# Decoder layer on eight cores: the second quantisation's rounding by an 8-bit store and a ScalarE copy

## The chip, the cores and the metric

The kernel runs on all 8 cores of one Trainium2 chip. Each core computes one of eight sequences with the same weights; no data passes between cores. The time is that of the slowest core in device microseconds, as a median of runs.

## What is computed

A pre-norm decoder layer on x of shape 8 x 256 x 256: self-attention by a hyperbolic distance, cross-attention on a context of 77 tokens, and a feed-forward part. The feed-forward part is what matters here: two linear layers with ternary weights and activations quantised to 8 bits for each token, and between them a convolution of three taps and SiLU.

```python
def act_quant(x):
    scale = 127.0 / jnp.clip(jnp.max(jnp.abs(x), axis=-1, keepdims=True), 1e-05)
    return jnp.clip(jnp.round(x * scale), -128, 127) / scale
...
h = bit_linear(x, w1)
h = depthwise_conv1d(h.transpose(0, 2, 1), conv_w, conv_b)
h = h.transpose(0, 2, 1)
h = jax.nn.silu(h)
return bit_linear(h, w2)
```

The second `bit_linear` quantises h (256 tokens, 1024 features): for each token the largest absolute value over all features gives the scale, each value is multiplied by it and rounded to an integer, and the matrix product with w2 is taken over these integers.

## The kernel before

Each engine has its program written by hand, with semaphores between them, and every instruction runs in the order in which it stands. Features lie on the 128 partitions, so h is Y, 8 chunks of [128 features x 256 tokens]; they are worked on in four **pairs** of chunks, i = 0 to 3, each 128 x 512.

The end of the program runs so. ScalarE applies SiLU to the pairs in the order 0, 2, 3, 1 (`SILU_ORDER`). TensorE transposes each pair into PSUM (L532), and VectorE takes the largest absolute value over features from there (L762). After the fourth, VectorE joins the maxima (L766), clips (L768) and takes the reciprocal (L770), which is one number for each token, on the partitions. TensorE spreads it along the free axis of all partitions by four small matmuls (L485, `pe_zrow`): a first copy in the PSUM bank `pB[1]`, a second in `pB[2]`.

Then the **second quantisation**, around which the change lies. VectorE scales pairs 0, 3 and 2 from Y by the row in `pB[1]` (`scale_y`, L774) into YZ, in f32. ScalarE copies the second row from PSUM to SBUF (`act_row`, L949), and GpSimd scales pair 1 with that (L774 too), since it works on SBUF alone. Rounding is by adding and subtracting ROUND = 1.5 x 2^23: VectorE does both in one pass that writes bf16 into ZQ (`dve_zq`, L782) for pairs 0, 2 and 1, and ScalarE does it for pair 3 in two passes (`act_zq`, L961 and L963), with the constants read as a bias from the tiles `plus_round` and `minus_round`. Last, TensorE multiplies ZQ by W2 in bf16 (`pe_f`, L546), 4 matmuls for each pair and 16 in all, pairs in the order 0, 2, 3, 1 (`ZQ_ORDER`), two accumulators in PSUM, one for each half of the tokens. In the last pair the two matmuls of the first token half come first. VectorE then scales each half and adds the residual (`dve_out`, L788), and SyncE and ScalarE issue the two output transfers (L991). Dummy matmuls (`pe_warm`, L262) stand at several places of TensorE's program, two of them between L485 and L546.

In the trace the tile names are those of the memory under them: Y and YZ are parts of S, ZQ is a part of U, `zrow` a part of E, OUT is Z.

Of the kernel before, what the change touches and what calls it, by code (L numbers as in the profile page):

```python
# [19 lines left out]
ALU = mybir.AluOpType  # L20
ACT = mybir.ActivationFunctionType
AX = mybir.AxisListType
F32 = mybir.dt.float32
BF16 = mybir.dt.bfloat16

NCORES = 8
P = 128
T, D = 256, 256
# [5 lines left out]
NC = FH // P  # L34
# [20 lines left out]
CONV_PAIRS = (0, 1)  # L55
SILU_ORDER = (0, 2, 3, 1)
POOL_YZ = (1,)
ACT_ZQ = 3
ZQ_ORDER = (0, 2, 3, 1)
TAPS = 3  # L60

# [1 line left out]
def layer(nc, x, ctxT, wqk, wv, wo, xwq, xbqk, xwkv, xbv, xwo, xbo, w1, cw, cb, w2, ident_d, parity_d, out):  # L63
    with ExitStack() as stack:
        def sb(name, shape, dt=F32):
            return stack.enter_context(nc.sbuf_tensor(name, shape, dt))
# [4 lines left out]
        def sem(name):  # L71
            return stack.enter_context(nc.semaphore(name))
# [4 lines left out]
        ones = sb("ones", [P, P])  # L77
        ident_b = sb("ident_b", [P, P], BF16)
        minus_half = sb("minus_half", [P, TT])
        minus_round, plus_round = sb("minus_round", [P, 1]), sb("plus_round", [P, 1])  # L80
# [7 lines left out]
        Wst = sb("Wst", [P, 2, DK * FH])  # L88
        W1 = sb("W1", [P, DK, FH], BF16)
        W2 = sb("W2", [P, NC, D], BF16)  # L90
        CW, CB = sb("CW", [P, NC, 3]), sb("CB", [P, NC])
# [15 lines left out]
        U = sb("U", [P, GROUPS, CH])  # L107
# [18 lines left out]
        def late(first, n, form="p c -> p c", **sizes):  # L126
# [14 lines left out]
        FXN = sb("FXN", [P, TT, D])  # L141
        XQT = sb("XQT", [P, DK, T], BF16)

# [7 lines left out]
        Y = S[:, 0:2, :].rearrange("p m c -> p (m c)").rearrange("p (c t) -> p c t", c=NC)  # L151
        HM = sb("HM", [P, TT, NC // 2])
        YZ = S[:, 2:4, :].rearrange("p m c -> p (m c)").rearrange("p (c t) -> p c t", c=NC)
        ZQ = U[:, 3, :].bitcast(BF16).rearrange("p (c t) -> p c t", c=NC)

        TAP = S[:, NG:NG + 2, :].rearrange("p m c -> p (m c)")[:, 0:TAPS * 2 * len(CONV_PAIRS) * P].rearrange("p (k c f) -> p k c f", k=TAPS, f=P)
# [5 lines left out]
        pB = [pB_banks[:, i, :] for i in range(4)]  # L162
# [37 lines left out]
            sem(s) for s in ("am_made", "iv_made", "f_rounded", "xq_full", "xq_read", "sr_full", "sr_read"))  # L200
        edge_set, h_full, h_read, tap1, tap0, tap2, taps_made, conv_full, act_made, hm_step, hT_full, hm_made = (
            sem(s) for s in ("edge_set", "h_full", "h_read", "tap1", "tap0", "tap2", "taps_made", "conv_full", "act_made", "hm_step", "hT_full", "hm_made"))
        z_step, zr_full, zr2_full, zr_read, yz_made, yz_made_p, yz_rounded, zq_made_a, zq_made, f_full, o_made = (
            sem(s) for s in ("z_step", "zr_full", "zr2_full", "zr_read", "yz_made", "yz_made_p", "yz_rounded", "zq_made_a", "zq_made", "f_full", "o_made"))

        norms = {}
        def y_bank(tt):
# [12 lines left out]
        def flat(ap):  # L220
            return ap.rearrange("p a b -> p (a b)")
# [313 lines left out]
        def pe_f(pe):  # L535
            pe.wait_ge(w_ready, 2)
            for i in range(NC // 2):
                if ZQ_ORDER[i] == ACT_ZQ:
                    pe.wait_ge(zq_made_a, 1)
                else:  # L540
                    pe.wait_ge(zq_made, DVE_ZQ.index(ZQ_ORDER[i]) + 1)
                chunks = (2 * ZQ_ORDER[i], 2 * ZQ_ORDER[i] + 1)
                for tt in range(TT):

                    for c in chunks:
                        last = pe.matmul((pB[3], pB[0])[tt][:, 0:D], ZQ[:, c, tt * P:(tt + 1) * P], W2[:, c, :],  # L546
                                         start=(c == 2 * ZQ_ORDER[0]), stop=(c == 2 * ZQ_ORDER[-1] + 1))
                    if i == NC // 2 - 1:
                        last.then_inc(f_full, 1)
# [223 lines left out]
        def scale_y(e, i, row, done):  # L773
            e.tensor_tensor(YZ[:, 2 * i:2 * i + 2, :], Y[:, 2 * i:2 * i + 2, :], row.unsqueeze(1).broadcast_to([P, 2, T]), ALU.mult).then_inc(done, 1)  # L774

        def dve_zq(v, i):

            if i in POOL_YZ:
                v.wait_ge(yz_made_p, POOL_YZ.index(i) + 1)
            else:  # L780
                v.wait_ge(yz_made, DVE_YZ.index(i) + 1)
            v.tensor_scalar(flat(ZQ[:, 2 * i:2 * i + 2, :]), flat(YZ[:, 2 * i:2 * i + 2, :]), ROUND, ROUND, ALU.add, ALU.subtract).then_inc(zq_made, 1)  # L782

        def dve_out(v, tt):
# [7 lines left out]
        def act_wsum(a, i, n):  # L792

            a.wait_ge(wst_in[i], 16)
            a.activation(S[:, NG + 2 * i + n, :], Wst[:, i, n * FH:(n + 1) * FH], ACT.Abs, accum_out=wsum[:, n, i:i + 1]).then_inc(w_abs, 1)
# [48 lines left out]
        def act_xT(a, tt):  # L844
            a.wait_ge(xT_full, tt + 1)
            a.activation(XNT[:, :, tt * P:(tt + 1) * P], pB[tt][:, 0:D].rearrange("p (k t) -> p k t", k=DK), ACT.Copy).then_inc(xT_read, 1)

        def act_sq(a, tt):
            a.wait_ge(qk_full, tt + 1)
            a.wait_ge(norms["B"]["rstd"], TT)  # L850
            a.activation(SQ[:, tt], qk_heads(tt), ACT.Square, scale=norms["B"]["rs"][:, tt:tt + 1]).then_inc(qk_sq, 1)  # L851

        def act_qk(a, tt):

            a.activation(E[:, 0:2, tt, :, 0:HD], qk_heads(tt), ACT.Identity, scale=norms["B"]["rs"][:, tt:tt + 1]).then_inc(qk_put, 1)
# [10 lines left out]
        def act_eT(a, n):  # L866
            a.wait_ge(eT_full, n + 1)
            chunk_put(lambda dst, src: a.activation(dst, src, ACT.Copy), n)

        def act_distances(a, m):  # L870

            a.wait_ge(r_full, m + 1)
            a.activation(group_of(S, m), distances(m), ACT.Relu, scale=-2.0).then_inc(d_made, 1)
# [80 lines left out]
            for c in (2 * i, 2 * i + 1):  # L954
                a.activation(Y[:, c, :], HC[:, c, 1:T + 1], ACT.Identity, bias=CB[:, c:c + 1], scale=CW[:, c, 1:2]).then_inc(tap1, 1)

        def act_zq(a):

            i = ACT_ZQ
            a.wait_ge(yz_made, DVE_YZ.index(i) + 1)  # L960
            a.activation(YZ[:, 2 * i:2 * i + 2, :], YZ[:, 2 * i:2 * i + 2, :], ACT.Identity, bias=plus_round[:, :]).then_inc(yz_rounded, 1)  # L961
            a.wait_ge(yz_rounded, 1)
            a.activation(ZQ[:, 2 * i:2 * i + 2, :], YZ[:, 2 * i:2 * i + 2, :], ACT.Identity, bias=minus_round[:, :]).then_inc(zq_made_a, 1)  # L963

        def act_silu(a, i):
            if i in CONV_PAIRS:
# [27 lines left out]
        DVE_SUMS = [m for m in range(GROUPS) if m not in POOL_SUMS]  # L994
        halves = range(TT)
        DVE_PAIRS = [i for i in range(NC // 2) if i not in CONV_PAIRS]
        DVE_YZ = [0, ACT_ZQ, 2]
        DVE_ZQ = [i for i in ZQ_ORDER if i != ACT_ZQ]

        @block.sync  # L1000
        def _(sp):
# [55 lines left out]
        @block.scalar  # L1057
        def _(a):
            a.dma_start(ident[:, :], ident_d).then_inc(id_in, 16)
            a.preload_act_table(ACT.Sqrt)  # L1060
            for tt in halves:
                act_xT(a, tt)
            for tt in halves:
                act_sq(a, tt)
                act_qk(a, tt)
            act_wsum(a, 0, 0)
            act_eT(a, 0)
            act_wsum(a, 0, 1)
            act_eT(a, 3)
            act_eT(a, 5)  # L1070
            act_distances(a, 0)
            act_distances(a, 1)
            for m in range(NG):
                act_root(a, m)
            a.preload_act_table_set("natural_log_exp_and_others")
            for m in (0, 2):
                act_ln(a, m, 2)
                act_weights(a, m, 2)
            a.preload_act_table(ACT.Sqrt)
            for m in range(NG, 2 * NG):  # L1080
                act_root(a, m)
            a.preload_act_table_set("natural_log_exp_and_others")
            act_ln(a, NG, 2)
            act_weights(a, NG, 2)
            act_ln(a, NG + 2, 2)
            for m in (NG + 2, NG + 3):
                act_weights(a, m, 1)
            act_ot(a, 1)
            for bs in ((0, 1), (2, 3)):
                for b in bs:  # L1090
                    act_px(a, 0, b)
                for b in bs:
                    act_pT(a, 0, b)
            for b in range(NG):
                act_px(a, 1, b)
            for b in range(1, NG, 2):
                act_pT(a, 1, b)
            act_xo(a, 0)
            act_xo(a, 1)
            act_zxT(a)  # L1100
            a.preload_act_table(ACT.Silu)
            act_centre(a, 0)
            act_x2(a, 0)
            act_centre(a, 1)
            act_x2(a, 1)
            act_quant(a, 0)
            for tt in halves:
                act_xqT(a, tt)
            act_row(a, sr_full, pB[1], srow, sr_read)
            for i in DVE_PAIRS:  # L1110
                act_tap1(a, i)
            for i in SILU_ORDER:
                act_silu(a, i)
            act_row(a, zr2_full, pB[2], zrow, zr_read)
            act_zq(a)
            out_half(a, 1)

        @block.vector
        def _(v):
# [88 lines left out]
                dve_hm(v, i)  # L1208
            dve_quant2(v)
            v.wait_ge(zr_full, 1)  # L1210
            scale_y(v, 0, pB[1][:, 0:T], yz_made)
            dve_zq(v, 0)
            scale_y(v, ACT_ZQ, pB[1][:, 0:T], yz_made)
            scale_y(v, 2, pB[1][:, 0:T], yz_made)
            dve_zq(v, 2)
            dve_zq(v, 1)
            for tt in halves:
                dve_out(v, tt)

# [118 lines left out]
```

## Time and profile before

| | |
|---|---|
| median of 3 runs | 102.29 us (102.04 to 102.89) |
| the profiled execution: its time | 102.32 us |
| its span on the slowest core (core 2) | 100.3 us |
| spans of all cores | 98.5 to 100.3 us |
| TensorE busy | 76.3 us, 76% |
| VectorE busy | 74.6 us, 74% |
| ScalarE busy | 61.7 us, 62% |
| GpSimd busy | 36.2 us, 36% |

The span runs from a core's first to its last instruction; the time also holds what lies around it. Busy shares are means over stages that have different limits. In rows, PE is TensorE's matmuls, PEld its weight loads, DVE VectorE, ACT ScalarE, POOL GpSimd, and a q behind an engine's name its queue. L774 is a line of the kernel. Times are us from the span's start, all of core 2.

### The profile page before, as it was taken

Reading aid. Unit: us, or ns where it says so; the run is one execution under the profiler, and the core shown is the slowest. Engines: PE = TensorE matmul, PEld = TensorE weight load, DVE = VectorE, ACT = ScalarE, POOL = GpSimd, SP = SyncE. Lnnn points to the kernel's source line nnn. Section 1 sums busy time; section 2 is a strip of 40 time slices with the busy share of each in tenths; the row PEclk is TensorE's granted clock in tenths of the full one; section 3 lists DMA queues with packets and bytes.
Section 4 is the critical chain, followed back from the end, with each engine's and each line's share of the span. In section 5 each row is a group of like instructions: output and inputs, shape, how many; then the busy total and the mean of one; then the engine's idle time right before and its main releaser. Section 6 shows DMA issues by size and latency. Waiting matters only on the chain.

```text
span 100.3 us, 1908 instructions; the slowest of 8 cores (98.5 to 100.3 us)
## 1 busy us (share of the span) xinstructions
PE 76.3 (76%) x752; PEld 56.4 (56%) x752; DVE 74.6 (74%) x167; ACT 61.7 (62%) x83; POOL 36.2 (36%) x36
## 2 busy tenths in 40 slices
PE   0099989949688179995879588899779499997650
PEld 0053458849577079862448375776547178874240
DVE  0430685995999999999967788989565839976950
ACT  5030688689689999999996227427517654850430
POOL 7151001999999900000089912003911200000500
PEclk9999999975555555699999976999999999999998
DMA  1999999850000000000000000000000000000003
GB/s 48 224 194 287 374 270 217 229 90 0 0 7 0 0 3 7 0 0 0 0 3 7 0 0 0 0 0 7 0 0 0 0 0 0 0 0 7 0 0 105
DMA packets 4752, 5.21 MB, mean 52 GB/s; under 512 B 1083, under 2 KB 3976, under 8 KB 4744
## 3 DMA queue, kind: packets, MB, share of 16 engines
q1 hardware_dynamic: 4456, 4.90, 18.9%
q10 hardware_dynamic: 288, 0.20, 0.6%
q8 instruction: 6, 0.10, 0.4%
q14 instruction: 2, 0.02, 0.1%
HBM read 4.83 MB, written 0.26 MB: 51 GB/s over the span
## 4 chain that ended last, share of the span: by engine, by line
PE 26%; POOL 18%; issue 17%; DVE 15%; DMA 14%; ACT 4%; SPq 2%; DVEq 1%; POOLq 0%
DMA Wst<-in_w 14%; POOL U L979 9%; PE pB L522 5%; POOL S L807 4%; DVE MX L652 3%; POOL S L812 2%; POOL S L809 2%; PE pB L418 2%; PE pB L255 2%; PE pA L474 2%; PE pA L507 2%; DVE S L774 2%; PE pA L438 2%; PE pB L363 2%; PE pA L431 2%
## 5 line engine op out<-in xcount | busy, mean ns | idle before, releaser
L343 PE MATMUL pA<-QKT 20*128 20x128 f32 x80 | 5.7, 424 | 5.2 <-DVE U L599 3.9
L979 POOL TENSOR_TENSOR U<-S,R 128x1024 f32<-128x1024 f32 x4 | 9.3, 2370 | 0.0
L343 PEld LDWEIGHTS pA<-QKT 20*128 20x128 f32 x80 | 4.3, 290 | 6.5 <-DVE U L599 4.8
L896 ACT ACTIVATE U<-S 128x2048 f32<-128x2048 f32 (+1 forms) x5 | 7.7, 1567 | 0.3
L892 ACT ACTIVATE S<-U 128x2048 f32<-128x2048 f32 x4 | 7.6, 1902 | 0.2 <-DVE U L979 0.2
L244 POOL TENSOR_TENSOR Ers<-Eve,minus_half 128x1 f32<-128x1 f32 x2 | 1.1, 556 | 17.8 <-DVE Eve L234 17.8
L255 PE MATMUL pB<-ident,XN 128*128 128x128 f32 x8 | 2.4, 402 | 6.3 <-DVE XN L701 5.2
L807 POOL TENSOR_SCALAR S<-Wst 128x1024 f32<-128x1024 f32 x1 | 3.6, 3635 | 9.2 <-DMA Wst<-in_w 9.2
L774 POOL TENSOR_TENSOR S<-S,E 128x512 f32<-128x512 f32 x1 | 1.4, 1372 | 15.1 <-ACT E L949 15.1
L841 POOL TENSOR_SCALAR W<-Wst 128x2048 bf16<-128x2048 f32 x2 | 3.8, 1900 | 8.3 <-DVE Wst L835 8.3
L901 ACT ACTIVATE R<-R 128x308 f32<-128x308 f32 x8 | 3.5, 456 | 4.8 <-DVE R L657 4.8
L273 PE MATMUL pB<-Wqk,XNT 128*128 128x512 f32 x8 | 5.9, 903 | 0.0
L363 PE MATMUL pB<-U,V 128*32 128x128 f32 x128 | 5.8, 336 | 0.0
L589 DVE TENSOR_SCALAR U<-pA 128x1024 f32<-128x1024 f32 x4 | 4.9, 1218 | 1.2 <-PE pA L343 1.2
L438 PE MATMUL pA<-ident,R 128*77 128x128 f32 x32 | 5.5, 316 | 0.2
L909 ACT ACTIVATE PXT<-pA 77x512 f32<-77x512 f32 x6 | 3.5, 590 | 3.4 <-PE pA L438 3.4
L522 PE MATMUL pB<-U,S 128*128 128x256 f32 x24 | 5.5, 379 | 0.0
L438 PEld LDWEIGHTS pA<-ident,R 128*77 128x77 f32 x32 | 4.4, 174 | 1.5 <-ACT R L901 1.3
L255 PEld LDWEIGHTS pB<-ident,XN 128*128 128x128 f32 x8 | 1.1, 188 | 7.4 <-issue 5.0
L554 DVE TENSOR_REDUCE NRM<-R 128x32 f32<-128x512 f32 x2 | 1.4, 686 | 5.1 <-ACT R L851 5.1
L882 ACT ACTIVATE S<-U 128x1024 f32<-128x1024 f32 x4 | 4.2, 1052 | 1.4 <-DVE U L599 1.3
L363 PEld LDWEIGHTS pB<-U,V 128*32 128x32 f32 x128 | 4.6, 133 | 0.9 <-ACT U L896 0.4
(180 smaller groups left out, 224.9 us busy)
## 6 DMA issues: line engine op xcount, KB each, us to landing
Wst<-in_w SPq DMA_DIRECT2D x2, 1024.0 KB, 12.3
Wqk<-in_wqk SPq DMA_DIRECT2D x2, 256.0 KB, 4.8
XWkv<-in_xwkv SPq DMA_DIRECT2D x1, 512.0 KB
X<-in_x SPq DMA_DIRECT2D x1, 256.0 KB, 3.1
Wv<-in_wv SPq DMA_DIRECT2D x1, 256.0 KB, 6.8
Wo<-in_wo SPq DMA_DIRECT2D x1, 256.0 KB, 6.1
XWq<-in_xwq SPq DMA_DIRECT2D x1, 256.0 KB, 6.4
XWo<-in_xwo SPq DMA_DIRECT2D x1, 256.0 KB, 7.0
```

Source lines behind the costliest of these rows:

```text
L255: last = pe.transpose(bank[:, k * P:(k + 1) * P], src[:, tt, k * P:(k + 1) * P], ident[:, :])
L273: last = pe.matmul(pB[2 + tt][:, :], XNT[:, k, tt * P:(tt + 1) * P], Wqk[:, k, :], start=(k == 0), stop=(k == DK - 1))
L343: last = pe.matmul(banks[:, i, o:o + P], left[rows, kt * P:(kt + 1) * P], QKT[rows, c, 1, qh * P:(qh + 1) * P], start=True, stop=True)
L363: last = pe.matmul(pB[0][ROW * i:ROW * (i + 1), g * P:(g + 1) * P], V[:, kt, G * g + i, :], w[:, i, kt, :], start=(kt == 0), stop=(kt == T ...
L438: last = pe.transpose(pA[0:NS, b, j * P:(j + 1) * P], PX[:, tt, G * b + j, :], ident[:, :])
L522: last = pe.matmul(conv_bank(c), TAP[:, k, 2 * CONV_PAIRS.index(i) + c % 2, :], HC[:, c, k:k + T], start=(k == 0), stop=(k == TAPS - 1))
L589: v.tensor_scalar(group_of(U, m), inverses(m), RMAX, -2.0, ALU.min, ALU.mult).then_inc(rm_made, 1)
L807: g.tensor_scalar(half, part, 0.0, -2.0, ALU.min, ALU.mult).then_inc(abs_step, 1)
L882: a.activation(S[:, m, :], U[:, m, :], ACT.Sqrt)
L892: a.activation(S[:, m:m + n, :], U[:, m:m + n, :], ACT.Ln, bias=bias, scale=scale).then_inc(ln_made, n)
L896: a.activation(U[:, m:m + n, :], S[:, m:m + n, :], ACT.Exp, scale=-1.0 if m in ONE_ROOT else -2.0).then_inc(w_made, n)
L979: e.tensor_tensor(U[:, m, :], a[:, m, :], b[:, m, :], ALU.add).then_inc(made, 1)
```

## The change

The three pairs that VectorE scales (0, 2 and 3) are written by the scaling pass itself as 8-bit integers, into a tile YI that lies over a part of U of which nothing is needed any more. The add and subtract of ROUND falls away for them. ScalarE turns each of the three into bf16 by one Copy pass into ZQ. Pair 1 stays as it was: scaled by GpSimd, rounded by VectorE. VectorE's scalings now stand in the order 0, 2, 3. TensorE waits for ScalarE's semaphore for pairs 0, 2 and 3, and for VectorE's for pair 1; its order of work is unchanged.

```diff
-ACT_ZQ = 3
+ACT_ZQ = (0, 2, 3)
...
+        YI = U[:, 4, :].bitcast(I8)[:, 0:NC * T].rearrange("p (c t) -> p c t", c=NC)
...
             for i in range(NC // 2):
-                if ZQ_ORDER[i] == ACT_ZQ:
-                    pe.wait_ge(zq_made_a, 1)
+                if ZQ_ORDER[i] in ACT_ZQ:
+                    pe.wait_ge(zq_made_a, ACT_ZQ.index(ZQ_ORDER[i]) + 1)
                 else:
-                    pe.wait_ge(zq_made, DVE_ZQ.index(ZQ_ORDER[i]) + 1)
+                    pe.wait_ge(zq_made, POOL_YZ.index(ZQ_ORDER[i]) + 1)
...
+        def dve_yi(v, i):
+            v.tensor_tensor(YI[:, 2 * i:2 * i + 2, :], Y[:, 2 * i:2 * i + 2, :], pB[1][:, 0:T].unsqueeze(1).broadcast_to([P, 2, T]), ALU.mult).then_inc(yi_made, 1)
+
         def dve_zq(v, i):
...
-            i = ACT_ZQ
-            a.wait_ge(yz_made, DVE_YZ.index(i) + 1)
-            a.activation(YZ[:, 2 * i:2 * i + 2, :], YZ[:, 2 * i:2 * i + 2, :], ACT.Identity, bias=plus_round[:, :]).then_inc(yz_rounded, 1)
-            a.wait_ge(yz_rounded, 1)
-            a.activation(ZQ[:, 2 * i:2 * i + 2, :], YZ[:, 2 * i:2 * i + 2, :], ACT.Identity, bias=minus_round[:, :]).then_inc(zq_made_a, 1)
...
+            a.wait_ge(yi_made, ACT_ZQ.index(i) + 1)
+            a.activation(ZQ[:, 2 * i:2 * i + 2, :], YI[:, 2 * i:2 * i + 2, :], ACT.Copy).then_inc(zq_made_a, 1)
...
             act_row(a, zr2_full, pB[2], zrow, zr_read)
-            act_zq(a)
+            for i in ACT_ZQ:
+                act_zq(a, i)
             out_half(a, 1)
...
             v.wait_ge(zr_full, 1)
-            scale_y(v, 0, pB[1][:, 0:T], yz_made)
-            dve_zq(v, 0)
-            scale_y(v, ACT_ZQ, pB[1][:, 0:T], yz_made)
-            scale_y(v, 2, pB[1][:, 0:T], yz_made)
-            dve_zq(v, 2)
-            dve_zq(v, 1)
+            for i in ACT_ZQ:
+                dve_yi(v, i)
+            for i in POOL_YZ:
+                dve_zq(v, i)
```

VectorE's order from the reciprocal of the second quantisation to the end, before the change (in brackets the semaphores for which an instruction waits):

```order
L770 RECIPROCAL rc<-ac 128x2 [waits z_step]
L771 TENSOR_SCALAR iv<-ac,wmean 128x2
L774 TENSOR_TENSOR S<-S,pB 128x512 [waits zr_full]
L782 TENSOR_SCALAR U<-S 128x512 [waits yz_made]
L774 TENSOR_TENSOR S<-S,pB 128x512 x2
L782 TENSOR_SCALAR U<-S 128x512 [waits yz_made]
L782 TENSOR_SCALAR U<-S 128x512 [waits yz_made_p]
L788 SCALAR_TENSOR_TENSOR Z<-pB,iv,X 128x256 [waits z_step,x2_made,f_full] x2
```

and with the change:

```order
L772 RECIPROCAL rc<-ac 128x2 [waits z_step]
L773 TENSOR_SCALAR iv<-ac,wmean 128x2
L779 TENSOR_TENSOR U<-S,pB 128x512 [waits zr_full]
L779 TENSOR_TENSOR U<-S,pB 128x512 x2
L784 TENSOR_SCALAR U<-S 128x512 [waits yz_made_p]
L790 SCALAR_TENSOR_TENSOR Z<-pB,iv,X 128x256 [waits z_step,x2_made,f_full] x2
```

The roundings of pairs 0 and 2 are gone, the three scalings stand next to each other and write into U (YI), and the one rounding left is that of pair 1.

ScalarE's order at the same place, from its last SiLU pass to its output transfer, before:

```order
L969 ACTIVATE S<-pB,CB 128x256 [waits conv_full] x2
L949 ACTIVATE E<-pB 128x256 [waits zr2_full]
L961 ACTIVATE S<-S,plus_round 128x512 [waits yz_made]
L963 ACTIVATE U<-S,minus_round 128x512 [waits yz_rounded]
L991 DMA out<-Z 128x256 [waits o_made]
```

and with the change:

```order
L968 ACTIVATE S<-pB,CB 128x256 [waits conv_full] x2
L951 ACTIVATE E<-pB 128x256 [waits zr2_full]
L962 ACTIVATE U<-U 128x512 [waits yi_made] x3
L990 DMA out<-Z 128x256 [waits o_made]
```

Two passes with a bias tile have become three copies from U (YI) to U (ZQ), each behind its own count of `yi_made`.

## Rows read from the trace of the kernel before

**Rows 1.** Spans of the cores, the slowest: span, mean granted TensorE clock.

```profile
core 2: 100.3 us, clock 0.878
```

**Rows 2.** Chain that ended last: start us, us, what ran.

```profile
92.10 0.72 PE pB L485 x4
...
92.85 0.70 DVE S L774
93.57 0.43 DVE U L782
94.00 1.20 DVE S L774 x2
...
95.23 0.44 DVE U L782
95.66 0.04 issue
95.71 1.29 PE pB L546 x10
...
97.03 0.06 DVE Z L788
```

**Rows 3.** Timeline: start us, us, engine, line, operation, out<-in, shapes, count, [idle before].

```profile
92.85 0.69 DVE L774 TENSOR_TENSOR S<-S,pB 128x512 f32<-128x512 f32 x1 [0.68 <-PE pB L485]
...
93.30 0.38 ACT L949 ACTIVATE E<-pB 128x256 f32<-128x256 f32 x1 [3.35 <-PE pB L485]
93.57 0.43 DVE L782 TENSOR_SCALAR U<-S 128x512 bf16<-128x512 f32 x1
93.76 1.37 POOL L774 TENSOR_TENSOR S<-S,E 128x512 f32<-128x512 f32 x1 [15.11 <-ACT E L949]
93.92 1.28 DVE L774 TENSOR_TENSOR S<-S,pB 128x512 f32<-128x512 f32 x2
...
94.14 0.60 PE L546 MATMUL pB<-W,U 128*128 128x256 bf16 x4 [0.46 <-DVE U L782]
94.63 0.72 ACT L961 ACTIVATE S<-S,plus_round 128x512 f32<-128x512 f32 x1 [0.95 <-DVE S L774]
95.23 0.76 DVE L782 TENSOR_SCALAR U<-S 128x512 bf16<-128x512 f32 x2
95.39 0.72 ACT L963 ACTIVATE U<-S,minus_round 128x512 bf16<-128x512 f32 x1
...
95.71 1.50 PE L546 MATMUL pB<-W,U 128*128 128x256 bf16 x12 [0.97 <-DVE U L782]
```

**Rows 4.** Groups by form, VectorE: line, shapes, count | busy, mean ns.

```profile
L835 DVE TENSOR_SCALAR Wst<-Wst 128x1024 f32<-128x1024 f32 x4 | 2.7, 684 | 0.0
...
L782 DVE TENSOR_SCALAR U<-S 128x512 bf16<-128x512 f32 x3 | 1.2, 424 | 0.1
...
L726 DVE TENSOR_SCALAR FXN<-FXN,sc 128x256 f32<-128x256 f32 x1 | 0.4, 353 | 0.1
```

**Rows 5.** Timeline, VectorE from 42 us: f32 additions of 1024 elements.

```profile
43.83 2.35 DVE L979 TENSOR_TENSOR U<-U,S 128x1024 f32<-128x1024 f32 x2
...
46.73 1.22 DVE L979 TENSOR_TENSOR U<-U,S 128x1024 f32<-128x1024 f32 x1
```

**Rows 6.** Groups by form, ScalarE: passes without a bias tile.

```profile
L879 ACT ACTIVATE S<-S 128x1024 f32<-128x1024 f32 x4 | 3.9, 1044 | 0.0
...
L973 ACT ACTIVATE S<-S 128x512 f32<-128x512 f32 x2 | 1.3, 626 | 0.8 <-DVE S L757 0.8
...
L905 ACT ACTIVATE OT<-pB 128x512 f32<-128x512 f32 x1 | 0.6, 597 | 0.8 <-PE pB L363 0.8
```

**Rows 7.** Timeline, ScalarE: four passes of 1024 elements in a row.

```profile
40.93 3.90 ACT L879 ACTIVATE S<-S 128x1024 f32<-128x1024 f32 x4
```

**Rows 8.** Groups by form, GpSimd: two-source pass of 512 elements.

```profile
L812 POOL TENSOR_TENSOR S<-S 128x512 f32<-128x512 f32 x1 | 1.3, 1278 | 0.1
```

**Rows 9.** Windows: stretch, then busy of PE, PEld, DVE, ACT, POOL, granted clock, DMA.

```profile
94.14:97.50 3.36, 2.10 (x16) 1.30 (x16) 2.29 (x6) 1.44 (x2) 0.99 (x1) 1.00 0.00 0
```

More of the change, by code:

```diff
@@ L24 @@
 BF16 = mybir.dt.bfloat16
+I8 = mybir.dt.int8
 NCORES = 8
@@ L202, in layer @@
             sem(s) for s in ("edge_set", "h_full", "h_read", "tap1", "tap0", "tap2", "taps_made", "conv_full", "act_made", "hm_step", "hT_full", "hm_made"))
-        z_step, zr_full, zr2_full, zr_read, yz_made, yz_made_p, yz_rounded, zq_made_a, zq_made, f_full, o_made = (
-            sem(s) for s in ("z_step", "zr_full", "zr2_full", "zr_read", "yz_made", "yz_made_p", "yz_rounded", "zq_made_a", "zq_made", "f_full", "o_made"))
+        z_step, zr_full, zr2_full, zr_read, yi_made, yz_made_p, zq_made_a, zq_made, f_full, o_made = (
+            sem(s) for s in ("z_step", "zr_full", "zr2_full", "zr_read", "yi_made", "yz_made_p", "zq_made_a", "zq_made", "f_full", "o_made"))
         norms = {}
@@ L774, in scale_y @@
             e.tensor_tensor(YZ[:, 2 * i:2 * i + 2, :], Y[:, 2 * i:2 * i + 2, :], row.unsqueeze(1).broadcast_to([P, 2, T]), ALU.mult).then_inc(done, 1)
+        def dve_yi(v, i):
+            v.tensor_tensor(YI[:, 2 * i:2 * i + 2, :], Y[:, 2 * i:2 * i + 2, :], pB[1][:, 0:T].unsqueeze(1).broadcast_to([P, 2, T]), ALU.mult).then_inc(yi_made, 1)
         def dve_zq(v, i):
[L778 to L781, printed above, removed]
+            v.wait_ge(yz_made_p, POOL_YZ.index(i) + 1)
             v.tensor_scalar(flat(ZQ[:, 2 * i:2 * i + 2, :]), flat(YZ[:, 2 * i:2 * i + 2, :]), ROUND, ROUND, ALU.add, ALU.subtract).then_inc(zq_made, 1)
@@ L955, in act_tap1, with act_zq @@
                 a.activation(Y[:, c, :], HC[:, c, 1:T + 1], ACT.Identity, bias=CB[:, c:c + 1], scale=CW[:, c, 1:2]).then_inc(tap1, 1)
-        def act_zq(a):
-            i = ACT_ZQ
-            a.wait_ge(yz_made, DVE_YZ.index(i) + 1)
-            a.activation(YZ[:, 2 * i:2 * i + 2, :], YZ[:, 2 * i:2 * i + 2, :], ACT.Identity, bias=plus_round[:, :]).then_inc(yz_rounded, 1)
-            a.wait_ge(yz_rounded, 1)
-            a.activation(ZQ[:, 2 * i:2 * i + 2, :], YZ[:, 2 * i:2 * i + 2, :], ACT.Identity, bias=minus_round[:, :]).then_inc(zq_made_a, 1)
+        def act_zq(a, i):
+            a.wait_ge(yi_made, ACT_ZQ.index(i) + 1)
+            a.activation(ZQ[:, 2 * i:2 * i + 2, :], YI[:, 2 * i:2 * i + 2, :], ACT.Copy).then_inc(zq_made_a, 1)
         def act_silu(a, i):
@@ L996, in layer @@
         DVE_PAIRS = [i for i in range(NC // 2) if i not in CONV_PAIRS]
-        DVE_YZ = [0, ACT_ZQ, 2]
-        DVE_ZQ = [i for i in ZQ_ORDER if i != ACT_ZQ]
         @block.sync
```

## The prediction

> **What bounds the kernel now.** I read four views: the span of each core, the chain of work that ended last, then the timeline of its last 8 us, and last the groups by form, for prices. The kernel before has a slowest core of 100.3 us, core 2 [rows 1]; the execution took 102.32 us, 0.03 above the median of the runs shown (102.29), so the two can be used alike. The change touches only what comes after the second quantisation's scale is known, so the end of the chain is what counts. It goes there from TensorE's spreading of the scale (ends 92.82) to VectorE's first scaling at 92.85, to the first rounding at 93.57, to two more scalings from 94.00, to a rounding at 95.23, to the last twelve f matmuls at 95.71 and to the first output half at 97.03 [rows 2]. From 92.85 to 95.66 it is VectorE alone; behind 97.03 stand only the output halves and their transfers, 100.3 - 97.03 = 3.3 us, which the change leaves alone.
>
> The timeline shows why [rows 3]. VectorE has six passes to do in one line: scale 0, round 0, scale 3, scale 2, round 2, round 1. TensorE gets pair 0 at 94.14, works 0.60 us, and idles 0.97 us until pair 2 is rounded at 95.66. Meanwhile ScalarE rounds pair 3 in two passes (94.63 to 96.11), and GpSimd has scaled pair 1 by 95.13; that pair then waits for VectorE until about 95.57. When pair 2 arrives, pairs 3 and 1 are only just ahead of need, so twelve matmuls run as one train of 1.50 us. A matmul of it takes 0.27 us and the next starts (1.50 - 0.27)/11 = 0.112 us later. The first output half waits for the tenth of them: 95.71 + 9 x 0.112 + 0.27 = 96.99, against 97.00 in the chain.
>
> **The change, part by part.** Everything up to 92.85 is the same on all engines, and so are the GpSimd pass and ScalarE's copy of the row at 93.30.
>
> *VectorE.* Removed: two roundings (0.43 us each) from between the scalings; the three scalings now follow each other without a wait. Two of them in a row take 1.28 us at 0.68 each, so one starts 0.60 after the other [rows 3]. They start at 92.85, 93.45 and 94.05 and end at 93.54, 94.13 and 94.74. That they store 8-bit integers is shown by no row. The nearest is the rounding, which stores bf16: 424 ns for 512 elements. Scalar passes that store f32 take 353 ns for 256 and 684 for 1024 [rows 4]; a straight line between them gives 353 + (684 - 353)/3 = 463 at 512. The narrow store is no dearer than the wide one, so I price the 8-bit store at zero; a gain is excluded as the scaling keeps its two sources and its 512 elements. From above I bound it by the same pass at twice the elements: two additions of 1024 take 2.35 us, one 1.22 [rows 5].
>
> *ScalarE.* Removed: two passes of 722 ns with a bias read from a tile (94.63 to 96.11). Added: three copies from 8-bit to bf16 with no such bias. Rows without a bias tile: 597 ns for a copy from PSUM, 626 for a Silu pass SBUF to SBUF, both 512 wide [rows 6]. I take 0.62. Bounds: 0.60 below, 0.72 above if the copy costs like the passes removed; and 1.04, the pass of 1024 elements [rows 6], if reading 8-bit data took two steps for each element, since no row here has ScalarE reading anything narrower than f32. Four passes of 1024 in a row take 3.90 us, so one starts (3.90 - 1.04)/3 = 0.95 after the other, 0.09 less than its duration [rows 7]; a 0.62 pass thus follows after 0.53. The row copy holds ScalarE from 93.30; the next pass may start at 93.68 less 0.09, at 93.6. So: copy 0 from 93.60 to 94.22; copy 2 waits for its scaling (94.13) and one semaphore step of 0.03, as between 92.82 and 92.85 [rows 2], so 94.16 to 94.78; copy 3 likewise, 94.77 to 95.39.
>
> The Trainium skill, "ScalarE: Activation LUTs", section "What ACT_TABLE_LOAD costs", gives 186 ns + 0.833 ns for each element with immediate bias and about 93 ns more for a bias from a tile, the same for every function; that would be an estimate of 613 ns for the copy and end copy 3 at 95.38. The rows for f32 agree (626 against 722). Its section "Rules for kernel authors" speaks against the change: adds and multiplies belong on VectorE. By pass alone the rows side with it, 0.62 against 0.43.
>
> *TensorE.* It takes the pairs in the order 0, 2, 3, 1 as before. Pair 0: its matmuls wait for two semaphores, and before they started 0.14 after the rounding's end (94.00 to 94.14); so 94.22 + 0.14 = 94.36, which is 0.22 later than now. Its four matmuls issue until 94.36 + 0.45 = 94.81. Pair 2 is ready at 94.78 + 0.05 = 94.83, the step being that from 95.66 to 95.71 [rows 2]. Pair 3 at 95.39 + 0.05 = 95.44. Pair 1: GpSimd ends at 95.13 as before, VectorE rounds it from 95.16 to 95.59, ready at 95.64, while TensorE comes to it only at 95.44 + 4 x 0.112 = 95.89. The round of pair 1 has 0.25 us of cover; without that cover each tenth of a us that GpSimd is late would come through. The first output half waits for the sixth matmul from 95.44: 95.44 + 5 x 0.112 + 0.27 = 96.27, and starts at 96.30.
>
> *Sum.* 97.03 - 96.30 = 0.73 us earlier. All that follows moves with it. 102.32 - 0.73 = 101.59, I say 101.6 us, or 0.7% less. Of the 1.0 us idle of TensorE and the 0.86 us of VectorE roundings taken away, the rest goes to the later start of pair 0 and to the new chain of ScalarE copies, whose last waits for the third scaling. This path sets the end by 0.2 us over pair 1's. What is late next is pair 1: were copy 3 free, the end would be 95.64 + 0.11 + 0.27 = 96.02, 0.98 us earlier than now. That is the most that this edit can give. With copies of 0.72 us: 93.60, 94.23, 94.86 to 95.58, TensorE at 95.63, half at 96.49: 0.54 us gained, 101.8.
>
> **Rivals.**
>
> *A. ScalarE reads 8-bit data at half rate.* Passes of 1.04 that follow after 0.95: 93.60, 94.55, 95.50 to 96.54; TensorE 96.59, output half 97.45, 0.42 later than now: 102.7 us. For it: no row shows such a read. Against it: ScalarE's two removed passes take 722 ns whether they store f32 or bf16 [rows 3], so element size leaves no mark on the store side. It turns to a loss from a pass of about 0.9 us on (93.60 + 3 x 0.9 - 2 x 0.09 + 0.05 + 0.83 + 0.03 = 97.03).
>
> *B. VectorE's 8-bit store halves its rate.* Scalings of 1.22 that follow after 1.13: the third ends at 92.85 + 2 x 1.13 + 1.22 = 96.33, copy 3 at 96.98, TensorE 97.03, output half 97.89, 0.86 later: 103.2. Against it: the bf16 stores above cost nothing [rows 4].
>
> *C. GpSimd becomes the bound.* Its pass of pair 1 now runs beside three VectorE passes without a rounding between them. Its price now is 1.37, and that of a like pass of 512 elements elsewhere 1.28 [rows 8], so there is 0.1 us to win rather than to lose; it would have to take over 1.62 to set the end. At twice its price, 2.74, it would end at 96.50, and the half would start at 96.50 + 0.03 + 0.43 + 0.05 + 0.11 + 0.27 + 0.03 = 97.42: 0.39 later, 102.7. The Trainium skill, "SBUF — State Buffer", section "SBUF: two separate sides", says that VectorE in a two-port mode and GpSimd lock each other out; the overlap of the rounding at 93.57 with GpSimd's start at 93.76 would by it be part of the 1.37.
>
> *D. TensorE's clock falls in the longer gap ahead of pair 0* (0.68 us instead of 0.46). Matmuls at 1.2 GHz would follow after 0.22: eight of them cost 5 x 0.11 + 0.13 = 0.7 more, no gain, 102.3. Against it: the granted clock stays 1.00, 2.4 GHz, over the present gap of 0.97 us [rows 9].
>
> **How the numbers follow.** Forecast (0.5 to 0.9 us gained) 0.78; A 0.07; B 0.05; C 0.04; D 0.03; what is left, 0.03, is something outside the tail. A measurement of this kernel can tell about 1% (1.02 us) from no change; the runs of before spread from 102.04 to 102.89. Forecast, A, B, C and D all lie within 1% by their centres, so "within 1%" holds most of it: 0.76. The gain's ceiling of 0.98 is just under the bound and scatter of some tenths can carry 0.73 over it: 0.17. Slower by over 1% needs A and B together, or B with scatter: 0.07. The forecast's own range is 101.2 to 101.9; the range for 8 in 10 reaches down to the ceiling with scatter (102.32 - 0.98 = 101.3, less 0.3) and up to D and to most of A and C: 101.0 to 102.6.
>
> **What would show it.** In the profile after: three VectorE scalings with 8-bit output of about 0.68, back to back; three ScalarE copies of about 0.62, the second and third released by VectorE; pair 0's matmuls 0.2 later than now, counted from the first scaling; the last eight in one train 2.6 us behind the first scaling's start instead of twelve at 2.9; first output half 3.45 us behind that start instead of 4.18. The forecast is wrong if the copies take 0.9 or more, if the scalings grow, if pair 1 is the last to be ready, or if the time up to the first scaling moves by itself.

## The result, and the profile after

| | before | with the change |
|---|---|---|
| median of 19 runs | 102.45 us (101.31 to 103.06) | 101.62 us (100.73 to 102.43) |
| profiled execution: time | 102.32 us | 101.63 us |
| its span, slowest core | 100.3 us (core 2) | 99.7 us (core 4) |
| first scaling to first output half, on each of 8 cores | 4.17 to 4.19 us | 3.47 us |

The ratio is 0.9935, with a 95% interval of 0.9906 to 0.9963: faster by 0.65%, less than 1%, and clear of no change. It is taken over the fast runs alone: in some executions, whatever the kernel, the cores of one half of the chip have a lower clock and take longer, so it is not quite the ratio of the two medians (0.992). The last line of the table is more exact. It is the start of the first output half's row (DVE, Z) less the start of the first scaling, read on each core from the timeline. It agrees on all eight cores to 0.02 us, while the whole time of the same kernel varies by 1.7 us. That variation lies ahead of the scaling, which starts between 91.1 and 93.2 us on the eight cores of the changed kernel, and behind the output half's start (3.0 to 3.5 us in both kernels). The change gives 4.18 - 3.47 = 0.71 us.

The end of the chain that ended last, with the change, core 4 (start us, us, what ran), against [rows 2]:

```profile
92.45 1.17 PE pB L487 x8
93.63 0.02 issue
93.65 0.38 ACT E L951
94.03 0.53 ACT U L962
94.56 0.14 issue
94.70 1.95 PE pB L548 x14
96.65 0.02 issue
96.67 0.06 DVE Z L790
```

The VectorE passes of [rows 2] are gone from it. In their place the chain goes by the first ScalarE copy and then down fourteen matmuls of TensorE. The view puts these matmuls down as one piece, but the 1.95 us hold waits too, since fourteen matmuls without a wait take 13 x 0.112 + 0.27 = 1.73. The timeline shows the waits, against [rows 3]:

```profile
93.20 1.88 DVE L779 TENSOR_TENSOR U<-S,pB 128x512 int8<-128x512 f32 x3 [0.68 <-PE pB L487]
...
93.93 1.82 ACT L962 ACTIVATE U<-U 128x512 bf16<-128x512 int8 x3
94.11 1.27 POOL L776 TENSOR_TENSOR S<-S,E 128x512 f32<-128x512 f32 x1 [15.11 <-ACT E L951]
...
94.70 2.15 PE L548 MATMUL pB<-W,U 128*128 128x256 bf16 x16 [0.66 <-ACT U L962]
95.21 0.33 PEld L548 LDWEIGHTS pB<-W,U 128*128 128x128 bf16 x4 [0.19 <-ACT U L962]
95.41 0.43 DVE L784 TENSOR_SCALAR U<-S 128x512 bf16<-128x512 f32 x1 [0.32 <-POOL S L776]
95.80 0.77 PEld L548 LDWEIGHTS pB<-W,U 128*128 128x128 bf16 x8 [0.27 <-ACT U L962]
96.67 0.88 DVE L790 SCALAR_TENSOR_TENSOR Z<-pB,iv,X 128x256 f32<-128x256 f32 x2 [0.84 <-PE pB L548]
```

TensorE's one long idle time ahead of pair 2 (0.97 us by its matmuls, 1.25 by its weight loads) has become two short waits for ScalarE, 0.19 ahead of pair 2's weight loads and 0.27 ahead of pair 3's; the gap ahead of pair 0 has grown from 0.46 to 0.66. The eight loads from 95.80 are pairs 3 and 1 in one train. The third scaling ends at 93.20 + 1.88 = 95.08, the third copy starts at 95.12 and ends at 93.93 + 1.82 = 95.75, and TensorE goes on at 95.80: that is the path, link by link. The new operations' own prices, from the view by line (duration ns min/median/max, first and last start, forms):

```profile
L779 DVE TENSOR_TENSOR U<-S,pB x3: 680/682/687, 93.2 to 94.4; 128x512 int8<-128x512 f32 x3
```

```profile
L962 ACT ACTIVATE U<-U x3: 625/630/632, 93.9 to 95.1; 128x512 bf16<-128x512 int8 x3
```

GpSimd's pass takes 1.27 (the row at 94.11) instead of 1.37, with the same work.

### The profile page after: what moved, and what is told of

It is laid out like the page before. It is cut to its first block, busy times and chain, and to the rows that moved or that the text cites. A ratio compares the mean times of both kernels' runs of the same rounds, so it can differ in the third digit from the quotient of the medians.

```text
span 99.7 us, 1907 instructions; the slowest of 8 cores (98.0 to 99.7 us)
## 1 busy us (share of the span) xinstructions
PE 76.7 (77%) x752; PEld 56.2 (56%) x752; DVE 73.9 (74%) x165; ACT 61.9 (62%) x84; POOL 36.0 (36%) x36
## 4 chain that ended last, share of the span: by engine, by line
PE 27%; issue 19%; POOL 18%; DMA 13%; DVE 13%; ACT 5%; SPq 2%; DVEq 1%; POOLq 0%
DMA Wst<-in_w 13%; POOL U L978 9%; PE pB L524 5%; POOL S L809 4%; DVE MX L654 3%; POOL S L814 2%; POOL S L811 2%; PE pB L420 2%; PE pB L257 2%; PE pA L476 2%; PE pB L548 2%; PE pA L509 2%; PE pA L440 2%; PE pB L365 2%; PE pA L433 2%
```

## The experiments

In all of them I read the distance from the first scaling to the first output half, called **the distance** here. It is the part of the time that the change touches, and within a kernel it is equal on all cores to 0.02 us. A single run's whole time says less: the run with the distance of 4.02 took 101.53 us, that with 3.59 took 102.05.

### The change for pair 3 alone

```diff
 (kernel before)
-  scale_y(v, ACT_ZQ, pB[1][:, 0:T], yz_made)
+  v.tensor_tensor(YI[pair 3], Y[pair 3], row in pB[1], ALU.mult)   # 8-bit
-  a.activation(YZ[pair 3], YZ[pair 3], ACT.Identity, bias=plus_round)
-  a.activation(ZQ[pair 3], YZ[pair 3], ACT.Identity, bias=minus_round)
+  a.activation(ZQ[pair 3], YI[pair 3], ACT.Copy)
```

> The kernel before, with the change made for pair 3 alone: VectorE stores it as 8-bit integers and ScalarE makes one copy instead of two roundings. Read is the distance from VectorE's first scaling to the first output half, 4.18 us before and 3.47 after. Theory (the roundings that stand between VectorE's scalings are what cost): copy 3 is ready 1.4 us after its scaling's start but pair 2 still comes at 2.86, so the distance stays 4.18 (4.15 to 4.20). Rival (ScalarE's two passes on pair 3 set the end, which were ready only 0.05 us ahead of need): the distance falls by 0.2 or more.

Measured: 4.16 to 4.17, one run of 102.65 us. Saving ScalarE 0.8 us moves the distance by 0.01 to 0.02, not by the 0.2 of the rival, as pair 2 is what TensorE waits for. Its timeline, core 3:

```profile
94.84 0.63 ACT L963 ACTIVATE U<-U 128x512 bf16<-128x512 int8 x1 [0.95 <-DVE U L1213]
95.44 0.76 DVE L784 TENSOR_SCALAR U<-S 128x512 bf16<-128x512 f32 x2
95.92 1.21 PEld L548 LDWEIGHTS pB<-W,U 128*128 128x128 bf16 x12 [1.25 <-DVE U L784]
```

Pair 3 is ready at 95.47, and the twelve matmuls still begin at 95.92, behind VectorE's rounding of pair 2.

### Pair 0's rounding back on VectorE

```diff
 (changed kernel)
-  dve_yi(v, 0)
+  scale_y(v, 0, pB[1][:, 0:T], yz_made)
+  dve_zq(v, 0)
   dve_yi(v, 2)
   dve_yi(v, 3)
```

> The changed kernel with one part undone: pair 0 is scaled in f32 and rounded on VectorE again; pairs 2 and 3 keep the 8-bit store and the copy. Theory (the third scaling, then its copy, sets the end): TensorE starts 0.2 us sooner than in the changed kernel, yet the third scaling ends 0.47 later, so distance first scaling to first output half 3.9 (3.85 to 3.95), over half of the gain lost. Rival (the start of pair 0's matmuls sets the end, each later step only follows it): 3.3.

Measured: 3.93 to 3.94, as the theory had it and not the rival's 3.3. One rounding of 0.43 us between the scalings costs 0.46, though it lets TensorE start 0.2 sooner. Its timeline, core 7:

```profile
93.39 0.43 DVE L784 TENSOR_SCALAR U<-S 128x512 bf16<-128x512 f32 x1
93.57 1.37 POOL L776 TENSOR_TENSOR S<-S,E 128x512 f32<-128x512 f32 x1 [15.12 <-ACT E L951]
93.73 1.28 DVE L779 TENSOR_TENSOR U<-S,pB 128x512 int8<-128x512 f32 x2
...
94.45 1.23 ACT L962 ACTIVATE U<-U 128x512 bf16<-128x512 int8 x2 [0.95 <-DVE U L779]
...
95.72 0.77 PEld L548 LDWEIGHTS pB<-W,U 128*128 128x128 bf16 x8 [0.27 <-ACT U L962]
```

The first scaling starts at 92.67, the second not before 93.73. GpSimd is back at 1.37.

So 0.46 of the 0.71 us are pair 0's rounding. The other 0.25 is the difference between this kernel and the one before, and it has another source. In both the third scaling ends 2.34 to 2.35 after the first. In the kernel before it is pair 2 that is scaled last; it is ready for TensorE at 2.86, with twelve matmuls still to do. Here it is pair 3, ready at 95.72 - 92.67 = 3.05, as its copy is slower than a rounding, but TensorE has done pair 2 by then and the first output half waits for four matmuls fewer: 4 x 0.112 - (3.05 - 2.86) = 0.26. This part thus hangs on the order of the scalings too, which the change turned from 0, 3, 2 to 0, 2, 3. What that order alone would give, with the roundings left on VectorE, no run here tells.

### Copies with a bias tile

```diff
 (changed kernel)
-  a.activation(ZQ[pair i], YI[pair i], ACT.Copy)
+  a.activation(ZQ[pair i], YI[pair i], ACT.Identity, bias=zero_bias)
```

> The changed kernel with the three ScalarE copies written as Identity with a bias read from a tile of zeros, the same values. Theory: 0.72 us each instead of 0.63, starting 0.63 apart; copy 3 ends at 0.73 + 1.26 + 0.72 = 2.71 after the first scaling instead of 2.55, distance 3.63 (3.58 to 3.70). Rival (VectorE's third scaling alone sets the pace): 3.56, only the last pass longer. Rival (pair 1 or the train from pair 0 sets the end): 3.47 unchanged.

Measured: 3.59 to 3.60. That lies between the theory's 3.63 and the first rival's 3.56. The three passes take 1.94 us together and 0.71 each, not 0.72 (core 6, whose first scaling starts at 93.44):

```profile
94.16 1.94 ACT L963 ACTIVATE U<-U,zero_bias 128x512 bf16<-128x512 int8 x3
```

```profile
L963 ACT ACTIVATE U<-U,zero_bias x3: 706/707/717, 94.2 to 95.4; 128x512 bf16<-128x512 int8 x3
```

They start (1.94 - 0.71)/2 = 0.62 apart, 0.09 less than their duration, which is ScalarE's own pace; the copies of the changed kernel start (1.82 - 0.63)/2 = 0.60 apart, at the pace of VectorE's scalings. The third pass ends at 96.10 - 93.44 = 2.66 instead of 2.55, 0.11 later, and the distance grows by 0.12. So it is the theory's path, with both its sizes 0.01 too large, and the two paces lie only 0.02 apart. The rival without any effect (3.47) falls: the third copy is on the path.

### f32 between the two engines

```diff
 (changed kernel)
-  v.tensor_tensor(YI[pair i], ...)
+  v.tensor_tensor(YZ[pair i], ...)
-  a.activation(ZQ[pair i], YI[pair i], ACT.Copy)
+  a.activation(ZQ[pair i], YZ[pair i], ACT.Copy)
```

> The changed kernel with f32 between VectorE and ScalarE instead of 8-bit integers. It leaves out the rounding of pairs 0, 2 and 3, which reach TensorE as unrounded products. Theory (narrow elements neither cost nor save time): scalings 0.68, copies 0.63, distance 3.47 (3.44 to 3.50). Rival (8-bit stores or reads have a price, or a saving, of their own): scalings or copies differ by over 0.02 us and the distance with them.

Measured: 3.46 to 3.47. The two groups have the same totals as with 8-bit integers (core 2):

```profile
92.78 1.88 DVE L779 TENSOR_TENSOR S<-S,pB 128x512 f32<-128x512 f32 x3 [0.68 <-PE pB L487]
...
93.51 1.82 ACT L962 ACTIVATE U<-S 128x512 bf16<-128x512 f32 x3
```

The element's width has no price on either side here. What the 8-bit store gives is the conversion to integers without a pass of its own, not speed. How it rounds, to the nearest or by cutting off, no run here shows.

### GpSimd delayed

```diff
 (changed kernel)
+  g.memset(U[:, 5, 0:256], 0.0)     # and 0:1024 in the second
   scale_y(g, 1, zrow[:, :], yz_made_p)
```

> The changed kernel with GpSimd writing zeros to 256 elements of an unused tile ahead of pair 1's scaling, about 0.25 us. Theory (pair 1 is ready at 2.69 after the first scaling and TensorE comes to it at 3.05, 0.36 of cover): distance first scaling to first output half stays 3.47. Rival (pair 1 sets the end): 3.7.

> As the run before with 1024 elements, about 0.9 us of delay. Theory: the cover of 0.36 is used up and pair 1 is ready at 2.69 + 0.89 = 3.58; distance 3.58 + 0.11 + 0.27 + 0.03 = 3.99 (3.9 to 4.1), more than half of the delay comes through. Rival (GpSimd's pass has still more cover): 3.47 to 3.8.

Measured: 3.46 to 3.47 with 256 elements, 4.01 to 4.02 with 1024. The second, core 4:

```profile
93.42 0.95 POOL L1051 MEMSET U<- 128x1024 f32 x1 [15.10 <-ACT E L951]
...
94.34 1.26 POOL L776 TENSOR_TENSOR S<-S,E 128x512 f32<-128x512 f32 x1
...
96.12 0.61 PE L548 MATMUL pB<-W,U 128*128 128x256 bf16 x4 [0.37 <-DVE U L784]
```

So pair 1's cover is real and finite: the first delay, 0.25 us (GpSimd's pass starts 1.16 after the first scaling instead of 0.91), vanishes; of the second, 0.89, 0.55 comes through, and 0.34 is cover.

### Pair 3 rounded by VectorE, then pair 2 copied in halves

Since VectorE waits 0.32 us for GpSimd in the changed kernel, I gave it pair 3's rounding, and in a second kernel let ScalarE copy pair 2 by chunks.

```diff
 (changed kernel)
-  dve_yi(v, 3)
+  scale_y(v, 3, pB[1][:, 0:T], yz_made)
+  dve_zq(v, 3)
 (second kernel, besides)
-  a.activation(ZQ[pair 2], YI[pair 2], ACT.Copy)
+  a.activation(ZQ[chunk 4], YI[chunk 4], ACT.Copy)
+  a.activation(ZQ[chunk 5], YI[chunk 5], ACT.Copy)   # TensorE takes each as it comes
```

> The changed kernel, but pair 3 is scaled in f32 and rounded by VectorE (which waits for GpSimd there anyway); pairs 0 and 2 keep the 8-bit store and the copy. Theory: pair 3 is ready at 2.36 after the first scaling instead of 2.60, so the last twelve matmuls form one train from pair 2's copy, ready at 2.04: distance 2.04 + 1.28 + 0.03 = 3.35 (3.30 to 3.40), 0.12 less than the changed kernel; against the kernel before a ratio of about 0.992. Rival (VectorE is the scarce engine and any rounding on it costs): 3.6 or more.

> As the run before, and ScalarE copies pair 2 in two passes of one chunk each, TensorE taking each chunk as it comes. Theory: TensorE starts pair 2 at 1.76 instead of 2.04 after the first scaling, chunk 2 of it is ready at 2.07, pair 3 at 2.36: distance 2.36 + 5 x 0.112 + 0.27 + 0.03 = 3.22 (3.15 to 3.30), 0.25 less than the changed kernel; ratio to the kernel before about 0.990. Rival (two shorter passes pay their fixed cost twice and nothing is won): 3.35 or more.

Measured: 3.38 to 3.39 in both; ratio to the kernel before 0.9911 (0.9876 to 0.9946) and 0.9884 (0.984 to 0.9927). The first came near its 3.35, but not by the path expected: TensorE does not run in one train from pair 2, it waits for pair 3. The second missed its 3.22 by 0.17. The cause stands in the first's timeline, core 7, whose first scaling starts at 93.60:

```profile
94.51 1.27 POOL L776 TENSOR_TENSOR S<-S,E 128x512 f32<-128x512 f32 x1 [16.79 <-ACT E L951]
...
95.52 0.54 DVE L784 TENSOR_SCALAR U<-S 128x512 bf16<-128x512 f32 x1
...
96.11 0.77 PEld L548 LDWEIGHTS pB<-W,U 128*128 128x128 bf16 x8 [0.18 <-DVE U L784]
```

Pair 3's rounding takes 0.54 us, not 0.43, and begins while GpSimd is at work until 95.78. In the second kernel it is the same, 546 ns:

```profile
L790 DVE TENSOR_SCALAR U<-S x2: 412/479/546, 95.1 to 95.6; 128x512 bf16<-128x512 f32 x2
```

There TensorE has pair 2 done sooner and then waits 0.27 for pair 3. Both end with pair 3 ready at 2.51 instead of 2.36, so halving pair 2 could win nothing; by 2.51 + 5 x 0.112 + 0.27 + 0.03 the distance is 3.37. Of the 0.15, 0.11 is the longer rounding, which my expectation had left out, and the rest the step from its end to TensorE.

### The overlap taken away

```diff
 (kernel with pair 3 on VectorE)
   g.wait_ge(zr_read, 1)
+  g.wait_ge(zq_made, 1)      # pair 3's rounding has ended
   scale_y(g, 1, zrow[:, :], yz_made_p)
```

> The kernel of e7 (pair 3 rounded by VectorE), but GpSimd begins pair 1's scaling only when that rounding has ended, so that no VectorE rounding and GpSimd scaling run together. In e7 and e8 the rounding of pair 3 began while GpSimd worked and took 0.54 us instead of 0.43; in the kernel before a rounding was running when GpSimd began, and GpSimd took 1.37 instead of 1.27. Theory (the two hold each other up when they overlap): rounding 0.41 to 0.43, GpSimd 1.26 to 1.28. Rival (the rounding behind two scalings, or of pair 3, is slow by itself): 0.54. The distance grows to about 4.6, pair 1 being late: 1.89 + 0.03 + 0.43 + 0.03 + 1.27 + 0.03 + 0.43 + 0.05 + 0.41.

Measured, core 3:

```profile
94.57 0.43 DVE L784 TENSOR_SCALAR U<-S 128x512 bf16<-128x512 f32 x1
...
95.14 1.26 POOL L776 TENSOR_TENSOR S<-S,E 128x512 f32<-128x512 f32 x1 [16.71 <-DVE U L784]
```

Rounding 0.43, GpSimd 1.26: both have the short duration once they don't overlap. The distance is 4.70, 0.1 above the 4.6 expected; the step from VectorE's end (95.00) to GpSimd's start took 0.14 where I had 0.03. With this, three cases hold together. A rounding that runs as GpSimd starts lengthens GpSimd's pass by 0.10 and keeps its own 0.43 (kernel before, and pair 0 back on VectorE). A rounding that starts while GpSimd runs is itself longer by 0.11, and GpSimd keeps its 1.27. It is the one that starts second that pays. Scalings, one source of which is in PSUM, leave GpSimd at 1.27. The Trainium skill, "SBUF — State Buffer", section "SBUF: two separate sides", says that a VectorE instruction in a two-port mode and a GpSimd one exclude each other for the whole instruction. The traces agree that they meet and that the second one is held up, but not in size: pair 3's rounding, where it was 0.54, started 0.26 us before the end of GpSimd's row and lost 0.11.

### Halves on ScalarE, and one chunk on VectorE

```diff
 (changed kernel; first)
-  a.activation(ZQ[pair i], YI[pair i], ACT.Copy)         # i = 2, 3
+  a.activation(ZQ[chunk 2i], YI[chunk 2i], ACT.Copy)
+  a.activation(ZQ[chunk 2i+1], YI[chunk 2i+1], ACT.Copy)
 (second, besides: chunk 7 not on ScalarE)
   for i in ACT_ZQ: dve_yi(v, i)
+  v.tensor_copy(ZQ[chunk 7], YI[chunk 7])
 (both, TensorE, pairs 2 and 3: the wait for the pair's first copy stays)
+  for c in chunks:
+      pe.wait_ge(zq_made_a, c - 2)       # in the second, chunk 7 waits for VectorE's copy
```

> The changed kernel, pairs 2 and 3 copied by ScalarE in two passes of one chunk (256 elements) each, TensorE taking each chunk as it comes; VectorE rounds pair 1 alone. Theory: passes of 0.40 that follow after 0.31; the last of pair 3 starts 0.31 after the first, 1.91 + 0.31 = 2.22, ends 2.62, TensorE 2.67 with six matmuls until the first output half is whole: 2.67 + 5 x 0.112 + 0.27 + 0.03 = 3.53 if all eight of pairs 3 and 1 lay behind it, but two are done by then, so 2.67 + 3 x 0.112 + 0.30 = 3.31 (3.28 to 3.40). Rival (the fixed cost of two more passes eats it): 3.47 or more.

> As e9, but the second chunk of pair 3 is turned from 8-bit integers into bf16 by a VectorE copy of 256 elements, beside ScalarE's copy of the first. Theory: the VectorE copy takes 0.27 to 0.43, plus 0.1 if it is held up by GpSimd's scaling, so both chunks are ready at 2.4 and TensorE, done with pair 2 at 2.4, takes twelve matmuls less four from there: 2.4 + 5 x 0.112 + 0.27 + 0.03 = 3.26; pair 1, rounded after the copy, is ready at 2.8 as TensorE comes to it at 2.85: distance 3.26 to 3.38, a ratio to the kernel before of about 0.99. Rival (the copy pushes pair 1's rounding past TensorE's need): 3.4 or more.

Measured: 3.35 to 3.36 and 3.34 to 3.35; ratios to the kernel before 0.9911 (0.988 to 0.9942) and 0.9914 (0.9878 to 0.995). Both beat the changed kernel's distance by about 0.12 and lie in the ranges expected, and in both the rival falls. In the first the weights of the last chunk are loaded at 2.71 after the first scaling, and 2.71 + 3 x 0.112 + 0.27 + 0.03 = 3.35. The second gives no more than the first although I expected 0.05 more of it. Its timeline, core 4, whose first scaling starts at 92.92:

```profile
94.83 0.41 DVE L1220 CAST U<-U 128x256 bf16<-128x256 int8 x1
...
95.38 0.35 PEld L549 LDWEIGHTS pB<-W,U 128*128 128x128 bf16 x4 [0.22 <-ACT U L970]
```

The VectorE copy of chunk 7 ends at 95.24, before ScalarE's copy of chunk 6 (94.86 + 0.40 = 95.26), so it holds nothing up. What is late is TensorE, which takes up chunk 6 only 0.12 after its copy's end, where in the changed kernel it followed a copy after 0.05 (95.75 to 95.80). The cause is in the edit: ahead of a pair's first chunk TensorE's program now waits twice for the same copy, once for the pair and once for the chunk. In the first kernel, core 7, chunk 6 has the two waits and chunk 7 has one:

```profile
95.54 0.40 ACT L970 ACTIVATE U<-U 128x256 bf16<-128x256 int8 x1
```

```profile
96.00 0.11 PEld L549 LDWEIGHTS pB<-W,U 128*128 128x128 bf16 x2
```

Chunk 7's copy ends at 95.94 and its weights are loaded from 96.00, 0.05 to 0.06 later; chunk 6, copied by 95.64, is taken up at 95.75, 0.11 later. It is the waits and not the size of the copy: pair 0, a whole pair with two waits in every kernel, shows the long step (changed kernel: copy done at 94.55, weight loads at 94.67), pairs 2 and 3 of the changed kernel, whole pairs with one wait, the short one. All eight cores show the same. In the second kernel the step is on the path, and with one wait I would expect a distance of about 3.35 - 0.06 = 3.29, an estimate that no run tests.

The ratios of these four versions all overlap that of the changed kernel, so their whole times don't tell them from it; their distances, shorter by 0.08 to 0.12 on every core, do.

## Why the prediction was right, and where it was not

**The sum.** Forecast 101.6 us and 0.73 us gained; measured 101.62 us, and 0.71 us in the stretch that the change touches. The likeliest case came in, "within 1%" too. The sum stands by the 0.71. That the whole times agree to 0.02 us is luck: the forecast was counted from one execution of 102.32 us, while the medians of 19 differ by 0.83 and the ratio stands for 0.67 (0.4 to 1.0 by its interval).

**The links.** After the first scaling, forecast and measured: pair 0's matmuls at 1.51 and 1.50; pair 2's at 1.98 and 2.01 (its weight loads); the end of the third scaling at 1.89 and 1.88; of the third copy at 2.54 and 2.55; pair 3's matmuls at 2.59 and 2.60; the output half at 3.45 and 3.47. Shown by experiment and not only by the sum: the rounding between the scalings cost most of it (put back: 3.93; pair 3's two passes alone: 0.01 to 0.02), and the third copy is on the path (passes longer by 0.08: 3.59).

**Prices.** The 8-bit store at zero (683 ns on average before and after) and the copy at 0.62 (0.63) stand, confirmed by the same distance with f32 between. Rivals A and B fall with that. Rival D falls too: the granted clock of the stretch is 1.00, that is 2.4 GHz, through the gap of 0.66 us ahead of pair 0:

```profile
93.00:97.00 4.00, 3.20 (x24) 1.87 (x22) 2.64 (x5) 2.10 (x4) 1.27 (x1) 1.00 0.00 0
```

(window view, columns as in [rows 9]). Rival C did not come about either: pair 1 had cover, which the runs with GpSimd delayed put at 0.34.

**Steps that missed.** First, "so are the GpSimd pass and ScalarE's copy of the row", the same as before: GpSimd's pass fell from 1.37 to 1.27, as the rounding it met at its start is gone. I had named 0.1 to win there and left it out of the sum, and it changes only pair 1's cover, 0.34 instead of 0.25. Second, and wrong by its own arithmetic, the ceiling: "were copy 3 free, the end would be 95.64 + 0.11 + 0.27 = 96.02, 0.98 us earlier than now", "the most that this edit can give", and "what is late next is pair 1". With pair 2 ready at 94.83 the last twelve matmuls alone take until 94.83 + 9 x 0.112 + 0.27 = 96.11, and the output half starts at 96.14: what is late next is the train from pair 2, and the ceiling is 0.89. No version here goes beyond it: pair 3 on VectorE gives 4.18 - 3.39 = 0.79, the best one 4.18 - 3.34 = 0.84. The forecast did not rest on that step, its chance of "faster by over 1%" did. Third, "two roundings (0.43 us each) from between the scalings": only pair 0's stands between them, pair 2's comes behind the last one. The sum is not touched, as it starts from the end of the third scaling, but the account of the gain is: 0.46 for the one rounding, and 0.25 from the pair scaled last being third in TensorE's order, a change of order that the prediction did not name as a source of gain.

**The Trainium skill's rule.** "ScalarE: Activation LUTs", section "Rules for kernel authors" of the Trainium skill, keeps adds and multiplies on VectorE. By pass the trace agrees (0.43 against 0.63), and still the move gains. The 8-bit store had taken the add away, and what decided was what a pass on VectorE puts off: pair 0's rounding delayed two scalings. Where no scaling stands behind it, the rule holds here: pair 3 rounded by VectorE is 0.08 better (3.39 for 3.47).

## What to carry to other kernels

Where an engine both produces for others and finishes some of the work itself, look at what its finishing passes put off: here 0.43 us of rounding delayed every later scaling, so its price at the end was 0.46 though the pass on the other engine is slower. Where a store can convert by itself, try it: here the conversion to 8 bits cost the producer nothing (0.68 us either way). Look at which piece of work becomes ready last and how much stands behind it at the consumer: with pair 0 back on VectorE, the last pair was ready 0.19 us later than before and the output half still began 0.25 sooner, with four matmuls fewer behind it. For a gain under 1%, measure the stretch between two events of the same core; it told 0.02 us apart where the whole time scatters by 1.7 us. Before calling a ceiling, work out every resource with the path removed, the consumer's own train of work included.

## What was not expected of the hardware

When a VectorE rounding (f32 to bf16, both in SBUF) and a GpSimd pass overlap, the one that starts second takes longer: GpSimd by 0.10 us (1.37 for 1.27), VectorE by 0.11 (0.54 for 0.43); kept apart, neither does. TensorE resumed 0.05 to 0.06 us after the copy that it waited for, of half a pair or of a whole one, where its program has one wait there, and 0.11 to 0.12 where it has two.
